# Layer norm, attention and 16 experts on one core: the last two dense products move inside the expert loop, and the last stores use two queues

## What was changed

`down(6)` and `down(7)` move on TensorE from ahead of steps 0 and 1 to ahead of steps 3 and 5 of the loop; `add_z(6)` and `add_z(7)` move on VectorE to ahead of steps 4 and 6. `attend(7)` moves from ahead of step 0 to ahead of the whole loop. The dense products write bank 4, so slots 0 to 6 use bank 5 alone for their second transposes, and each waits there for the copy of the slot before. From slot 7 on the two banks alternate as before. The output stores of parts 4, 5, 7 and 8 move from ScalarE's queue to SyncE's, behind its last load.

```diff
--- before.py
+++ after.py
@@ -56,10 +56,12 @@
 TAIL = tuple((c, 2) for c in range(0, C - 2, 2)) + ((C - 2, 1), (C - 1, 1))
 TAIL_PE = (0, 1)
 TAIL_DVE = (2, 3, 4, 5, 6, 7, 8)
-TAIL_OUT = (2, 0, 3, 1, 4, 5, 6, 7, 8)
+TAIL_OUT = (2, 3, 0, 1, 6)
+TAIL_SP = (4, 5, 7, 8)
 COVER = tuple((2 * t * P + NE * (P - 1)) // P for t in DONE)
 FETCH = {59: 0, 61: 1, 63: 2, 65: 3, 74: 4, 76: 5}
 LOOPED = 60
+SOLO = 6
 NW = 11
 KEPT = 4
 RAW = 8
@@ -258,6 +260,9 @@
                     between[j]()
                 run(j)
 
+        def ra_bank(j):
+            return 5 if j < SOLO else 5 - j % 2
+
         def has(j):
             return 0 <= j < NS
 
@@ -354,6 +359,11 @@
             for j in range(COVER[3], NS):
                 sp.wait_ge(d_y[j % UN], 16 * (j // UN + 1))
             fetch(8)
+            for i in TAIL_SP:
+                c, w = TAIL[i]
+                sp.wait_ge(s_f2, TAIL_DVE.index(i) + 1)
+                sp.dma_start(out_v[:, c:c + w, :],
+                             X[:, c * CL:(c + w) * CL, :].rearrange("p (c b) e -> p c (b e)", b=CL)).then_inc(d_o, 16)
             sp.wait_ge(d_o, 16 * len(TAIL))
 
 
@@ -736,11 +746,8 @@
                     dve.wait_ge(r_dn, j - 1)
                     dve.tensor_scalar(yb[:, v, :], PS[:, 6 + b, 0:P], RX[:, v, CWT:CWT + 1], None, ALU.mult).then_inc(r_y, 1)
 
-            def dense_six():
-                attend(7, False)
-                add_z(6)
-
-            steps(run, {0: dense_six, 1: lambda: add_z(7)})
+            attend(7, False)
+            steps(run, {4: lambda: add_z(6), 6: lambda: add_z(7)})
 
             for n, i in enumerate(TAIL_DVE):
                 c, w = TAIL[i]
@@ -882,7 +889,7 @@
                 if has(j - 1):
                     b = (j - 1) % 2
                     act.wait_ge(r_at, j)
-                    act.activation(raT[0:FH, b, :], PS[0:FH, 5 - b, 0:2 * P], ACT.Copy).then_inc(r_att, 1)
+                    act.activation(raT[0:FH, b, :], PS[0:FH, ra_bank(j - 1), 0:2 * P], ACT.Copy).then_inc(r_att, 1)
 
             act.wait_ge(k_r1, 1)
             steps(run)
@@ -1119,10 +1126,12 @@
                 if has(j - 1):
                     b = (j - 1) % 2
                     pe.wait_ge(r_a, j)
-                    if j == 2:
+                    if 1 < j <= SOLO + 1:
+                        pe.wait_ge(r_att, j - 1)
+                    if j == SOLO + 2:
                         pe.wait_ge(s_za, NG)
-                    pe.transpose(PS[0:FH, 5 - b, 0:P], ra[:, b, 0:FH], ident)
-                    pe.transpose(PS[0:FH, 5 - b, P:2 * P], ra[:, b, FH:F], ident).then_inc(r_at, 1)
+                    pe.transpose(PS[0:FH, ra_bank(j - 1), 0:P], ra[:, b, 0:FH], ident)
+                    pe.transpose(PS[0:FH, ra_bank(j - 1), P:2 * P], ra[:, b, FH:F], ident).then_inc(r_at, 1)
                 if has(j - 2):
                     b = j % 2
                     e = expert(j - 2)
@@ -1138,7 +1147,7 @@
                     ins.then_inc(r_dn, 1)
 
             read_expert(0, 0)
-            steps(run, {0: lambda: down(6), 1: lambda: down(7)})
+            steps(run, {3: lambda: down(6), 5: lambda: down(7)})
 
             pe.wait_ge(r_xl, NS)
             for n, i in enumerate(TAIL_PE):
```

## The program it belongs to

```python
# x: 16 x 256 x 128, all float32; N = 4096 tokens
xn = layernorm(x)
# attention over the first axis, 16 heads of 8: each token's own q.k
q, k, v = xn_heads @ Wq.T, xn_heads @ Wk.T, xn_heads @ Wv.T
probs = softmax(sum(q * k, -1) / sqrt(128), axis=0)
attn = probs[..., None] * v.sum(axis=1)[:, None]
# experts: top 2 of 16, inner width 176
scores = softmax(xn @ gate_w + gate_b)
cw = weights of the two largest scores, 0 elsewhere
y = sum_e cw[e] * ((silu(xn @ w1[e] + b1[e]) * (xn @ w3[e] + b3[e])) @ w2[e] + b2[e])
# shared dense part, inner width 352
z = silu(xn @ sw1 + sb1) * (xn @ sw3 + sb3) @ sw2 + sb2
out = x + attn + y + z
```

## The kernel as it stood

| what | value |
|---|---|
| median of 3 runs | 225.47 us (223.74 to 227.22) |
| the profiled execution: its own time, its span | 223.74 us, 221.9 us |
| TensorE busy | 210.2 us (95%) |
| VectorE busy | 176.4 us (80%) |
| GpSimd busy | 152.3 us (69%) |
| ScalarE busy | 118.3 us (53%) |
| the last VectorE addition (L751) | 218.12 to 218.54 us |
| the last output store, as issued on ScalarE's queue | 218.93 us |

### Its profile

How to read it: one execution, slowest core, us unless ns; L and a number is a source line. 1 busy time by engine, 2 the same in 40 slices (tenths; PEclk the granted TensorE clock), 3 DMA queues, 4 the chain that set the end, 5 groups by cost and what they waited for, 6 DMA issues and landing times.

```text
span 221.9 us, 4869 instructions
## 1 busy us (share of the span) xinstructions
PE 210.2 (95%) x1317; PEld 167.0 (75%) x1317; DVE 176.4 (80%) x493; ACT 118.3 (53%) x338; POOL 152.3 (69%) x171
## 2 busy tenths in 40 slices
PE   7899989999999999998999999999999999999970
PEld 6665568755578577436899999999999998999720
DVE  5999897988979898999477777777777776777693
ACT  2339798514213543443266766667666675666420
POOL 8216457777777777777777777777776776677730
PEclk9969999999999999999999999999999999999998
DMA  6999941111344853111123434344333579585487
GB/s 167 360 343 431 239 109 59 55 61 60 108 135 148 269 154 109 53 62 60 53 67 98 117 116 117 102 121 119 114 103 104 141 237 287 142 212 172 143 242 266
DMA packets 27579, 33.59 MB, mean 151 GB/s; under 512 B 4818, under 2 KB 23506, under 8 KB 27202
## 3 DMA queue, kind: packets, MB, share of 16 engines
q1 hardware_dynamic: 20788, 21.30, 33.9%
q0 software_dynamic: 4576, 9.91, 13.2%
q10 hardware_dynamic: 2192, 2.10, 2.7%
HBM read 18.95 MB, written 14.33 MB: 150 GB/s over the span
## 4 chain that ended last, share of the span: by engine, by line
PE 47%; issue 21%; POOL 14%; DMA 7%; DVE 6%; ACT 3%; SPq 1%
POOL ydram L425 10%; PE PS L988 7%; PE PS L956 6%; PE PS L955 6%; POOL xslot L416 4%; PE PS L1115 4%; PE PS L1136 4%; PE PS L965 3%; PE PS L943 3%; DMA kc<-in_kc 3%; PE PS L924 3%; PE PS L975 2%; DMA ydram<-fw 2%; PE PS L974 2%; DVE X L751 2%
## 5 line engine op out<-in xcount | busy, mean ns | idle before, releaser
L425 POOL DMA_INDIRECT ydram<-fw x79 | 75.7, 958 | 25.5 <-issue 24.4
L416 POOL DMA_INDIRECT xslot<-XR,idx x64 | 62.3, 973 | 23.9 <-issue 15.8
L1136 PE MATMUL PS<-fw 89*128 (+1 forms) x316 | 48.4, 275 | 0.1
L1136 PEld LDWEIGHTS PS<-fw 89*128 89x128 f32 (+1 forms) x316 | 41.4, 190 | 0.6 <-issue 0.5
L733 DVE TENSOR_TENSOR prod<-prod,PS 128x176 f32<-128x176 f32 x79 | 26.7, 338 | 18.7 <-ACT prod L881 18.6
L881 ACT ACTIVATE prod<-PS 128x176 f32<-128x176 f32 x79 | 25.1, 317 | 17.4 <-PE PS L1115 17.4
L877 ACT ACTIVATE rxh<-PS 128x128 fp32r<-128x128 f32 x79 | 21.9, 277 | 20.6 <-PE PS L1105 20.6
L1115 PE MATMUL PS<-w13h,rxh 128*128 x79 | 32.2, 407 | 0.1
L885 ACT ACTIVATE fw<-PS 88x256 f32<-88x256 f32 x79 | 30.0, 379 | 0.6 <-PE PS L1125 0.6
L737 DVE TENSOR_SCALAR fw<-PS,fw 128x128 f32<-128x128 f32 x79 | 27.7, 351 | 1.4 <-PE PS L1136 1.3
L729 DVE TENSOR_TENSOR rxl<-PS,rxh 128x128 fp32r<-128x128 f32 x79 | 23.0, 291 | 6.0 <-ACT rxh L877 1.0
(11 more groups left out here) (146 smaller groups left out, 337.1 us busy)
## 6 DMA issues: line engine op xcount, KB each, us to landing
fw<-xslot SPq DMA_DIRECT2D x79, 72.0 KB, 3.1
fw<-in_w SPq DMA_DIRECT2D x1, 2816.0 KB, 15.9
X<-in_x SPq DMA_DIRECT2D x8, 256.0 KB, 6.3
XR<-ydram SPq DMA_DIRECT2D x4, 512.0 KB, 4.1
out<-X ACTq DMA_DIRECT2D x7, 256.0 KB, 2.6
fw<-in_w SPq DMA_DIRECT2D x1, 1536.0 KB, 17.9
xnT<-ydram SPq DMA_DIRECT2D x3, 512.0 KB, 3.8
ydram<-fw POOLq DMA_INDIRECT x79, 2.4
```

The source lines that it names most:

```text
L416: pool.indirect_dma_start(xslot, bass.IndirectOffsetOnAxis(ap=idx[:, k, t:t + 1], axis=0), XR[:, t, :], None).then_inc(d_sc[k][h][q], 16)
L425: pool.indirect_dma_start(ydram, bass.IndirectOffsetOnAxis(ap=RX[:, v, TOK:TOK + 1].bitcast(I32), axis=0), yb[:, v, :], None).then_inc(d_y ...
L1136: ins = pe.matmul(PS[:, 6 + b, 0:P], raT[0:n, b, k * P:(k + 1) * P], w2[0:n, bass.ds(e * 2 * P + k * P, P)], start=(k == 0), stop=(k == 1))
```

## Forecast, written ahead of the run

It took TensorE, full through the expert loop, as the bound, with GpSimd at the same pace: slots 2.5 us later, less 0.7 us of row-load waits and 0.4 us of stores, net +1.4 us, less a little: 226.6 us, range 223.8 to 229.3.

## Measured

Slower: a run takes 2.3% more time than it did.

The changed kernel takes 229.71 us (median of 12 runs, 228.11 to 233.04), the kernel before 225.26 us on the same chips (12 runs, 222.43 to 229.95). The ratio is 1.0227, 95% interval 1.0185 to 1.0269: slower by 5.1 us (4.2 to 6.1); whether by more than 2% the interval leaves open.

The account below looks back on a forecast made before the run.

Parts of the forecast that it names:

- The direction: Whole kernel: slower, net +1.4 us, less a little; chances 0.04 faster by over 2%, 0.87 within 2%, 0.09 slower by over 2%.
- the slots start early: Loop start: the 1.28 us wait goes away, slots 0 to 2 start early, first result near 108.4 instead of 111.6 us.
- The main term: Later slots of the loop: 5.7 us of dense work inside a full TensorE, result at 114.1 + 1.26k instead of 111.6 + 1.26k, 2.5 us later.
- hide the additions: Early slots of the loop: VectorE hides the two additions; no cost was put on them.
- GpSimd ends only about 1 us later: End of the loop: GpSimd, scattering one slot per 1.26 us and busy until 112 us, ends only about 1 us later.
- TensorE's waits for row loads shrink by 0.7 us: Near 185 and 190 us: because GpSimd ends only about 1 us later, these waits shrink by some 0.7 us.
- sharing the stores takes back 0.4 us: End of the kernel: sharing the stores takes back about 0.4 us, last sum at 218.5, last store issued at 218.9.
- The solo bank costs nothing: Early slots on one bank: no cost, since the bank's copy is done before the next transpose.
- The opposite case: Loop start and end: early slots carry through, since the wait and start-up latencies were TensorE's loss; stores save 0.5 us more: 223.8 us.

## Looking back

### Why the prediction was wrong

**The direction was right, the size was not.** Forecast was 226.6 us, 1.1 us over the kernel before: the slots start early, then 5.7 us of dense work come back inside a full TensorE (2.5 us later), less 0.7 us of waits for row loads and 0.4 us of stores. Measured was a ratio of 1.0227 (1.0185 to 1.0269), 5.1 us more, and 229.71 us. The range ended at 229.3.

**The main cause: a dense product was taken out of a stretch where TensorE has nothing else to do and put where every us of TensorE is a us of the kernel.** With only this product, the first of the two, put back ahead of step 0, and all other parts of the change kept, the kernel took 1.0052 of the time before (1.0005 to 1.0098), where the whole change took 1.0227 (1.0185 to 1.0269) and, in a second set of runs, 1.0196 (1.0130 to 1.0262). Counted from the last work ahead of the loop, slot 10's result was 4.2 us late with the whole change and 0.7 us late with that product back. The profiles split the 3.5 us between:

- 2.55 us are the product itself. A kernel that filled the idle stretch with a useless copy of a dense product, and still owed both products inside the loop, had slot 10 at 27.5 us; with the real product in that place it was at 25.0 us.
- 0.85 us are the clock, and 0.1 us more came with it at slot 5 (the mean of two pairs of profiles: 0.97 us by slot 10, 0.85 of them already at slot 0). The changed kernel left TensorE idle for 3.7 us, and the profile shows a granted clock of 0.50 from 107 to 109 us, 1.2 instead of 2.4 GHz, as slots 0 to 2 were worked. With the stretch filled the clock stayed at 1.00 and slot 10 came at 27.5 instead of 28.5 us. In the timed runs that gain was about 1.6 us, with intervals that overlap (1.0123, 1.0045 to 1.0202, against 1.0196, 1.0130 to 1.0262), so it rests on the profiles. The Trainium skill, TensorE: Matmul & The Clock Gate, section Why this matters for your kernels, warns that an idle gap between bursts of matmuls sends the clock back to half. The trace of the changed kernel agrees.

**The other 0.7 us at slot 10.** 0.43 us come with product 7 and the two additions inside the loop, compared with both products and additions back in their old places. Of these, 0.40 us arise at slot 5 alone, where VectorE does the second addition ahead of the slot's subtraction; that the addition is the cause is read from its place, no kernel moved it alone. 0.29 us come with the early attention and the solo bank (slots 0 to 6 using bank 5 alone). Moving the second product itself costs nothing up to slot 3: in its old place it holds slot 0's result up by 2.8 us (11.88 instead of 9.07 us), inside the loop it holds slot 3's up by 2.7 us.

**The steps of the prediction, one by one.**

- The main term, each later slot 2.5 us later, was mis-sized. It was 4.2 us. The sum had slot 0's result 3.2 us sooner than before; it came 1.8 us sooner. The clock took 0.8 us of that: the prediction saw TensorE idle for 4 us and reckoned the work behind it at full clock. The other 0.7 us were there at full clock too: from slot 0's subtraction to its scaled result the kernel with the filler took 4.5 us, where the prediction had 3.8 (104.6 to 108.4). The two products then cost 5.4 us, a little less than the 5.7 forecast, but VectorE did not hide the additions as was held: the step at slot 5, behind the second of them, was 1.73 us in the changed kernel and 1.60 us with the filler, instead of 1.26.
- "GpSimd ends only about 1 us later" failed outright. It took GpSimd for a second bound because it needs 1.26 us per scatter too. In both kernels it starts each scatter in the steady part 0.8 to 1.1 us after the result is scaled. Its last scatter started at 212.18 us before and at 218.46 us after, which is 5.0 us later when both are counted from the last work ahead of the loop. Equal pace is not a queue: it follows, and cuts nothing off the delay.
- That TensorE's waits for row loads shrink by 0.7 us leaned on this and failed too: 1.14 us before, 2.08 and 2.31 us in two profiles of the changed kernel. Whether the rise belongs to the change stays open. Six kernels gave 1.05 to 2.51 us, and the kernel with the first product back, hardly later than the one before, had the most. The rise is 0.9 to 1.2 us of the loss in the profiles.
- That sharing the stores takes back 0.4 us held: from the last scaling to the end 11.9 us before and 11.6 us or less in all seven profiles with the stores on two queues.
- "The solo bank costs nothing" held within 0.3 us: with both products and additions back and the bank kept, the kernel took 1.0030 of the time before (0.9963 to 1.0097).
- The opposite case, the early slots carrying through, did not come: slot 0 was 1.8 us earlier counted from the last work ahead of the loop (9.89 instead of 11.65 us), and slot 3 already 3.7 us later.

**The sum that the traces give:** 4.2 us by slot 10, plus 0.9 us of row-load waits, minus 0.4 us of stores, is 4.8 us (unrounded 4.78), beside 5.1 us (4.2 to 6.1) in the timed runs. The two profiled spans differ by 6.1 us; the other 1.3 us arose in code that is the same in both, before the change begins. That they are chance is likely and not shown: the kernel before has one profile only.

### What to carry to other kernels

Where one engine is full for the whole rest of the kernel, look ahead of that part for the stretch where it idles on another engine's chain, and keep independent work there: moving 2.8 us of work out of it cost 2.55 us by the profiles, and leaving the stretch empty cost another 1.0 us, most of it (0.85 us) through the clock. An engine that runs at the same pace as the bound one and always starts right behind it is a follower; its own late start cannot be subtracted from the delay. When two profiles are compared, set both to the last common instruction ahead of the change, or the head's own scatter is read as its effect.

### What the hardware showed that was not expected

- The time at the low clock need not grow with the length of the wait ahead of it. Behind one wait of 3.71 us the granted clock was 0.50 from about 106.2 to 109.6 us. In the kernel with attention 7 back in its old place, TensorE waited 2.18 us, worked for about 1 us, in which the clock fell (at about 104.5 us), and waited 0.58 us more; the clock stayed at 0.50 to about 111.2 us. A wait of 1.45 us behind a dense product was followed by no fall.
- The clock also fell to half at 34 to 38 us of the changed kernel (granted 0.57 over the stretch), with TensorE busy throughout that stretch, and not there in the kernel before (1.00), with the same code. Over the eight profiles of this case the last work ahead of the loop started anywhere from 99.6 to 102.7 us.
